# Weight pieces split by Pool, then by VectorE with four buffers of halves, then by Pool beside the routed units; the output begins as a copy of the input rows

**Trace summary.** How to read it: one execution, slowest core, us unless ns; L and a number is a source line. 1 busy time by engine, 2 the same in 40 slices (tenths; PEclk the granted TensorE clock), 3 DMA queues, 4 the chain that set the end, 5 groups by cost and what they waited for, 6 DMA issues and landing times.

```text
span 995.3 us, 21009 instructions
## 1 busy us (share of the span) xinstructions
PE 876.8 (88%) x8292; PEld 845.6 (85%) x8292; DVE 675.1 (68%) x1043; ACT 445.3 (45%) x879; POOL 489.5 (49%) x443
## 2 busy tenths in 40 slices
PE   2879856759578996999999999999999999999995
PEld 2768756659578996999999999999999999999995
DVE  6535465366353664888889898898898888883332
ACT  4657553424223442544535445354443544434441
POOL 4455670405775321255647546465455655554433
PEclk9989977969889998999999999999999999999998
DMA  9999976957999986547886775776877655673320
GB/s 316 125 370 366 376 256 230 232 185 130 166 175 199 267 298 234 213 128 262 239 282 176 228 257 125 253 233 153 266 195 259 226 153 175 162 215 67 57 31 1
DMA packets 98624, 206.00 MB, mean 207 GB/s; under 512 B 23952, under 2 KB 61344, under 8 KB 94432
## 3 DMA queue, kind: packets, MB, share of 16 engines
q1 hardware_dynamic: 55840, 100.14, 35.0%
q0 software_dynamic: 27968, 45.01, 21.4%
q10 hardware_dynamic: 14720, 59.52, 16.0%
HBM read 132.37 MB, written 78.26 MB: 212 GB/s over the span
## 4 chain that ended last, share of the span: by engine, by line
PE 83%; issue 7%; DMA 4%; DVE 3%; ACT 2%; SPq 0%; POOLq 0%; POOL 0%; ACTq 0%; DVEq 0%
PE ps_low L646 14%; PE ps_low L647 12%; PE ps_low L648 12%; PE ps_o L750 11%; PE ps_o L751 10%; PE ps_o L752 10%; PE ps_y L788 3%; PE ps_x L706 2%; PE ps_s L796 2%; DMA rec_d<-mem 1%; DMA b1f<-b 1%; PE ps_y L646 1%; PE ps_y L647 1%; PE ps_y L648 1%; PE ps_y L780 1%
## 5 line engine op out<-in xcount | busy, mean ns | idle before, releaser
L646 PE MATMUL ps_low<-xT_hi,wf 128*128 128x256 f32 x880 | 257.3, 292 | 64.6 <-issue 52.3
L584 ACT ACTIVATE g_sb<-ps_low,b1f 128x256 f32<-128x256 f32 x440 | 182.6, 471 | 230.3 <-PE ps_low L648 223.2
L428 POOL DMA_INDIRECT out<-yb,meta_all x78 | 149.2, 1913 | 237.4 <-DVE yb L1068 169.3
L750 PE MATMUL ps_o<-wf,g_hi 128*128 128x256 f32 x880 | 252.3, 287 | 0.8 <-DVE yb L1065 0.8
L647 PE MATMUL ps_low<-xT_lo,wf 128*128 128x256 f32 x880 | 252.5, 287 | 0.0
L648 PE MATMUL ps_low<-xT_hi,wf 128*128 128x256 f32 x880 | 252.5, 287 | 0.0
L751 PE MATMUL ps_o<-wf,g_hi 128*128 128x256 f32 x880 | 247.2, 281 | 0.0
L752 PE MATMUL ps_o<-wf,g_lo 128*128 128x256 f32 x880 | 247.0, 281 | 0.0
L646 PEld LDWEIGHTS ps_low<-xT_hi,wf 128*128 128x128 f32 x880 | 173.0, 197 | 69.7 <-issue 56.8
L647 PEld LDWEIGHTS ps_low<-xT_lo,wf 128*128 128x128 f32 x880 | 172.8, 196 | 0.0
L648 PEld LDWEIGHTS ps_low<-xT_hi,wf 128*128 128x128 f32 x880 | 172.4, 196 | 0.0
(11 more groups left out here) (180 smaller groups left out, 1335.6 us busy)
## 6 DMA issues: line engine op xcount, KB each, us to landing
wf<-wsp SPq DMA_DIRECT2D x64, 512.0 KB, 5.6
mem<-decay_d ACTq DMA_DIRECT2D x32, 1024.0 KB, 5.3
wsp<-hl SPq DMA_DIRECT2D x44, 512.0 KB, 5.9
rec<-rec_d ACTq DMA_DIRECT2D x32, 640.0 KB, 7.7
rec_d<-mem SPq DMA_DIRECT2D x8, 2048.0 KB, 9.1
mem<-w_all SPq DMA_DIRECT2D x44, 256.0 KB, 6.7
wsp<-hl POOLq DMA_DIRECT2D x20, 512.0 KB, 6.8
raw<-w_all POOLq DMA_DIRECT2D x28, 256.0 KB, 7.3
```

The lines of the kernel that those rows point to most:

```text
L428: pool.indirect_dma_start(out[:, :], id_of(k, h), yb[k % 2][:, h, :], None, bounds_check=TOK - 1, oob_is_err=False, compute_op=ALU.add)\
L584: act.activation(g_sb[:, j, :], low[:, j // 2, (j % 2) * U:(j % 2 + 1) * U], ACT.Gelu_apprx_tanh, bias=b1f[:, j:j + 1]).then_inc(gelu_done, 1)
L646: pe.matmul(dst, lh, rh, start=(k == 0), stop=False)
L750: pe.matmul(dst, g_hi[p][:, j, own], wh, start=(j == 0 and m == 0), stop=False)
```

**Old kernel.**

| what | before |
|---|---|
| device time, median of 3 runs (lowest, highest) | 993.37 us (988.49, 998.95) |
| the profiled execution: own time, span | 997.27 us, 995.3 us |
| mean granted clock of TensorE | 0.954 |
| PE busy | 876.8 us (88%) |
| DVE busy | 675.1 us (68%) |
| ACT busy | 445.3 us (45%) |
| POOL busy | 489.5 us (49%) |
| HBM read and written | 132.37 MB, 78.26 MB |

**Task.**

```python
x = L0_attn_x                                  # (8, 512, 256)
xn = _layernorm(x, axis=-1)
x = x + _L0_attn_ref(xn, ...) + _L0_ffn_ref(xn, ...)

def _L0_attn_ref(x, Wq, Wk, Wv, Wo, W_gamma, b_gamma, W_lambda, b_lambda):
    ...                                        # H = 16 heads of DK = 16; q, k, v of x; k over its norm
    rho = (1.0 - lam) * gamma                  # one decay for each head and step
    def step(S, inp):
        q_t, k_t, v_t, rho_t = inp
        r = rho_t[..., None, None]
        S = r * S + (1.0 - r) * jnp.einsum('bhv,bhk->bhvk', v_t, k_t)
        y_t = jnp.einsum('bhv,bhvk->bhk', q_t, S)
        return (S, y_t)
    ...
    return jnp.einsum('btd,ed->bte', out, Wo)

def _L0_ffn_ref(x, ...):                       # D_FF = 1024, N_EXPERTS = 8, TOP_K = 2
    ...
    comb = jnp.zeros_like(routing).at[jnp.arange(U)[:, None], sel_idx].set(sel_w)
    shared_out = _ffn(xf, shared_w1, shared_b1, shared_w2, shared_b2)
    def body(acc, params):
        w1, b1, w2, b2, we = params
        return (acc + we[:, None] * _ffn(xf, w1, b1, w2, b2), None)
    ...
    return (shared_out + acc).reshape(B, T, D)
```

**Change tried.** Three things are changed. First, no piece is split by DVE in units 0 to 4; in units 5 to 14 DVE splits 3 and 2 in turn, 25 in all, from four raw buffers into four buffers of halves, which lie in memory that attention uses later. Second, the last 19 pieces are split by Pool with its own two buffers in units 16 to 31, two in units 16, 19 and 22 and one in each other. Third, the output is no longer cleared by eight stores of SP: Pool copies x into it by one transfer before the units, and the shared result is written to SBUF without the row of x, in one operation where there were two. SP's stores of decays and products also come ahead of its first loads of pieces for DVE.

```diff
 
 
 SPLIT = 28
-SPLITS = (4, 2, 4, 2, 2) + (3,) * (NS - 6)
+SPLITS = (0,) * 5 + (3, 2) * 5
 AHEAD = 4
+BY_DVE = sum(SPLITS)
+SPLITS_POOL = (2, 1, 1, 2, 1, 1, 2, 1) + (1,) * 8
...
         raw_later = [mem[:, m * PW:(m + 1) * PW] for m in range(AHEAD)]
+        hl_later = [mem[:, (4 + 2 * m) * PW:(6 + 2 * m) * PW] for m in range(AHEAD)]
...
@@ -293,38 +300,35 @@
                 store_rec(j)
 
             def load_piece(n):
-                if n < PIECES * (NE + 1):
-                    wait(sp, w_split, max(SPLIT, n - AHEAD + 1))
-                    sp.dma_start(by_half(n, raw_later[n % AHEAD]), piece_of(n)).then_inc(later_in[n % AHEAD], 16)
-
+                if n < SPLIT + BY_DVE:
+                    k = n - SPLIT
+                    wait(sp, d_split, k - AHEAD + 1)
+                    sp.dma_start(by_half(n, raw_later[k % AHEAD]), piece_of(n)).then_inc(later_in[k % AHEAD], 16)
+
+            sp.wait_ge(rT_cleared, 1)
+            sp.dma_start(decay_d.rearrange("(g r) t -> r g t", g=NG), rTs.rearrange("p (g t) -> p g t", g=NG))\
+                .then_inc(rows_stored, 16)
+            sp.wait_ge(PT_ready, NG)
+            sp.dma_start(prod_d.rearrange("(g r) t -> r g t", g=NG), PTs.rearrange("p (g t) -> p g t", g=NG))\
+                .then_inc(rows_stored, 16)
             sp.wait_ge(rho_ready, 2)
             for n in range(SPLIT, SPLIT + AHEAD):
                 load_piece(n)
-            n = SPLIT
-            for i, pieces in enumerate(SPLITS):
-                if i == 1:
-                    sp.wait_ge(rT_cleared, 1)
-                    sp.dma_start(decay_d.rearrange("(g r) t -> r g t", g=NG), rTs.rearrange("p (g t) -> p g t", g=NG))\
-                        .then_inc(rows_stored, 16)
-                    sp.wait_ge(PT_ready, NG)
-                    sp.dma_start(prod_d.rearrange("(g r) t -> r g t", g=NG), PTs.rearrange("p (g t) -> p g t", g=NG))\
-                        .then_inc(rows_stored, 16)
-                for _ in range(pieces):
-                    sp.wait_ge(w_split, n + 1)
-                    sp.dma_start(wsp[(n - PIECES) // PIECES, n % PIECES], hl[n % 2][:, :].bitcast(F32)).then_inc(
-                        later_stored[n % 2], 16)
-                    load_piece(n + AHEAD)
-                    n += 1
-                if 5 <= i < 5 + B:
-                    own = slice(NC * (i - 5), NC * (i - 4))
-                    sp.dma_start(out_tiles[:, own, :], zeros[:, 0, :].unsqueeze(1).broadcast_to([P, NC, D])).then_inc(
-                        out_cleared, 16)
+            for n in range(SPLIT, SPLIT + BY_DVE):
+                k = n - SPLIT
+                sp.wait_ge(d_split, k + 1)
+                sp.dma_start(wsp[(n - PIECES) // PIECES, n % PIECES], hl_later[k % AHEAD]).then_inc(
+                    later_stored[k % AHEAD], 16)
+                load_piece(n + AHEAD)
 
             def piece_ready(n):
-                if n + PIECES < SPLIT:
-                    sp.wait_ge(w_stored[n % 2], 16 * (n // 2 + 1))
+                n += PIECES
+                k = n - SPLIT
+                if 0 <= k < BY_DVE:
+                    sp.wait_ge(later_stored[k % AHEAD], 16 * (k // AHEAD + 1))
                 else:
-                    sp.wait_ge(later_stored[n % 2], 16 * ((n + PIECES - SPLIT) // 2 + 1))
+                    s = turn_of(n)
+                    sp.wait_ge(w_stored[s % 2], 16 * ((s - PIECES) // 2 + 1))
 
 
...
-                if e == 1:
-                    sp.wait_ge(shared_done, NS)
-                else:
-                    sp.wait_ge(o_add, done)
+                sp.wait_ge(o_add, done)
...
@@ -357,26 +358,27 @@
 
         @block.gpsimd
         def _(pool):
-            def load_raw(n):
-                if n < SPLIT:
-                    wait(pool, w_split, n - 1)
-                    pool.dma_start(by_half(n, raw[n % 2][:, :]), piece_of(n)).then_inc(raw_in[n % 2], 16)
-
-            def split(n):
-                load_raw(n + 1)
+            def load_raw(s):
+                if s < PIECES * (NE + 1) - BY_DVE:
+                    n = s if s < SPLIT else s + BY_DVE
+                    wait(pool, w_split, s - 1)
+                    pool.dma_start(by_half(n, raw[s % 2][:, :]), piece_of(n)).then_inc(raw_in[s % 2], 16)
+
+            def split(s):
+                n = s if s < SPLIT else s + BY_DVE
+                load_raw(s + 1)
                 own = n >= PIECES
-                m = n - PIECES
-                to = hl[n % 2][:, :] if own else wf[:, n, :]
-                pool.wait_ge(raw_in[n % 2], 16 * (n // 2 + 1))
+                to = hl[s % 2][:, :] if own else wf[:, n, :]
+                pool.wait_ge(raw_in[s % 2], 16 * (s // 2 + 1))
                 if own:
-                    wait(pool, w_stored[m % 2], 16 * (m // 2))
-                pool.tensor_copy(to[:, 0:PW], raw[n % 2][:, :]).then_inc(w_cast, 1)
-                pool.wait_ge(w_cast, n + 1)
-                pool.tensor_tensor(to[:, PW:2 * PW], raw[n % 2][:, :], to[:, 0:PW].bitcast(F32), ALU.subtract)\
+                    wait(pool, w_stored[s % 2], 16 * ((s - PIECES) // 2))
+                pool.tensor_copy(to[:, 0:PW], raw[s % 2][:, :]).then_inc(w_cast, 1)
+                pool.wait_ge(w_cast, s + 1)
+                pool.tensor_tensor(to[:, PW:2 * PW], raw[s % 2][:, :], to[:, 0:PW].bitcast(F32), ALU.subtract)\
                     .then_inc(w_split, 1)
                 if own:
-                    pool.wait_ge(w_split, n + 1)
-                    pool.dma_start(wsp[m // PIECES, m % PIECES], to.bitcast(F32)).then_inc(w_stored[m % 2], 16)
+                    pool.wait_ge(w_split, s + 1)
+                    pool.dma_start(wsp[n // PIECES - 1, n % PIECES], to.bitcast(F32)).then_inc(w_stored[s % 2], 16)
 
             def scatter_tile(n):
                 for a in range(2):
...
                                    of_head[a * HH + h].unsqueeze(1).broadcast_to([NT, DK, P])).then_inc(prod_spread, 16)
-            tile = 0
+            pool.dma_start(out[:, :], x[:, :]).then_inc(out_cleared, 16)
+            tile, piece = 0, SPLIT
             for i in range(NU + 1):
                 if NS <= i + 2 < NU:
                     gather(i + 2)
@@ -460,8 +463,12 @@
                     for n in range(tile, min(tile + 4, NT)):
                         scatter_tile(n)
                     tile = min(tile + 4, NT)
+                if NS <= i < NS + len(SPLITS_POOL):
+                    for s in range(piece, piece + SPLITS_POOL[i - NS]):
+                        split(s)
+                    piece += SPLITS_POOL[i - NS]
                 if i == NS + 1:
-                    pool.wait_ge(out_cleared, 16 * B)
+                    pool.wait_ge(out_cleared, 16)
                 b, c = divmod(i - A0 - 1, NC)
...
                     act.wait_ge(rho_ready, 2)
-                    act.wait_ge(w_split, PIECES * (NE + 1))
+                    act.wait_ge(d_split, BY_DVE)
+                    for m in range(AHEAD):
+                        act.wait_ge(later_stored[m], 16 * ((BY_DVE - 1 - m) // AHEAD + 1))
                     act.wait_ge(rows_stored, 32)
                     act.wait_ge(prod_spread, 16 * H)
                     for q in range(2):
...
                     own = res[:, 2 * i:2 * i + 2, :]
-                    dve.tensor_tensor(own, own, out2, ALU.add).then_inc(o_add, 1)
-                    dve.wait_ge(o_add, i + 1)
-                    dve.tensor_tensor(own, own, bias, ALU.add).then_inc(shared_done, 1)
+                    dve.tensor_tensor(own, out2, bias, ALU.add).then_inc(o_add, 1)
                     return
                 k = i - NS
...
-                    dve.wait_ge(w_split, SPLIT)
-                of = raw_later[n % AHEAD]
-                dve.wait_ge(later_in[n % AHEAD], 16 * ((n - SPLIT) // AHEAD + 1))
-                if n < SPLIT + 2:
-                    dve.wait_ge(w_stored[m % 2], 16 * (m // 2))
-                else:
-                    dve.wait_ge(later_stored[n % 2], 16 * ((n - SPLIT) // 2))
-                dve.tensor_copy(hl[n % 2][:, 0:PW], of).then_inc(w_cast, 1)
-                dve.wait_ge(w_cast, n + 1)
-                dve.tensor_tensor(hl[n % 2][:, PW:2 * PW], of, hl[n % 2][:, 0:PW].bitcast(F32), ALU.subtract)\
-                    .then_inc(w_split, 1)
+            def split(k):
+                of, to = raw_later[k % AHEAD], hl_later[k % AHEAD]
+                dve.wait_ge(later_in[k % AHEAD], 16 * (k // AHEAD + 1))
+                wait(dve, later_stored[k % AHEAD], 16 * (k // AHEAD))
+                if k == 0:
+                    dve.wait_ge(rows_stored, 32)
+                dve.tensor_copy(to[:, 0:PW].bitcast(F32R), of).then_inc(d_cast, 1)
+                dve.wait_ge(d_cast, k + 1)
+                dve.tensor_tensor(to[:, PW:2 * PW].bitcast(F32R), of, to[:, 0:PW], ALU.subtract).then_inc(d_split, 1)
 
             def scores_low(t):
...
                 if i < len(SPLITS):
-                    for n in range(SPLIT + sum(SPLITS[:i]), SPLIT + sum(SPLITS[:i + 1])):
```

(32 more changed lines are left out.)

**After the run.** The kernel now needs 1.5% less time.

Over 20 runs each, the kernel after took 978.55 us (964.3 to 989.95) and the kernel before 989.59 us (982.37 to 998.95). The ratio of after to before is 0.9849, 95% interval 0.9818 to 0.9880: 1.5% faster. The forecast was 938 us, 5.5% faster, in a range of 922 to 962 us. The direction was right, the size was not. (The ratio leaves out the 9 slowest of the 20 runs of the kernel after as disturbed, while the medians hold all runs, and by them it is 1.1% faster.)

The account below looks back on a forecast made before the run. The prediction took DVE's waits for stores of halves, which delay TensorE in the shared units, as the bound. 993 - 66 (units) - 6 (first routed weights) + 8 (leftover store waits) + 9 (Pool's pieces) = 938 us, range 922 to 962.

Parts of the forecast that it names:

- Step 1: Shared units before attention: DVE waits 90.5 us for stores of halves, so TensorE stands 52.2 us before first layers.
- Step 2: Shared units, 149.98 to 369.02 us: nearly all of 66.5 us lost returns, less 8 us for leftover store waits.
- Step 3: First routed weights: SP, free earlier, issues them earlier; 6 of the 11.72 us at the b1f transfer come back.
- Step 4: Pool's 64 scatters, 81 us, start near 200; ready near 305 us, before the first routed unit's need near 315.
- Step 5: Routed units: Pool's 19 pieces may not all fit its waits of 6 us each; 9 us charged.
- The rival: 16 routed units: delayed Pool brings keys and gathers 5 us or more late each; with late scatter 1005 us; slower 0.03.
- The sum: Whole kernel: 993 - 66 - 6 + 8 + 9 = 938 us.

**Why the prediction was right in its direction and wrong in its size.**

**The main cause of the measured outcome.** With no splits of VectorE in the first five units, and 25 in all instead of 44, the stores of halves left TensorE's path, and this is the gain: VectorE's 90.5 us of waits for stores and TensorE's 52.2 us of stops before first layers are gone from the trace after. The four buffers of halves had no part in it that can be measured, as long as the rows have two buffers: with two, units 2 to 16 took 188.4 us, with four 194.0 us. What the later start, the smaller number, the output that is no longer cleared and the shorter sum of the shared result gave each, no run tells. The gain is small since two new costs took most of it, 44.5 us against the 66.6 us that units 2 to 16 had lost before. First, TensorE now stops for the rows of the next shared unit, whose loads the scatters and the copy into the output make late: units 2 to 16 took 194.0 us, where TensorE's own work takes 164.2 us. Second, the 19 pieces on Pool slow the routed units: units 17 to 36 took 310.2 us, before 295.5 us. With four buffers for the rows the kernel took 0.9624 of the time before instead of 0.9849; with Pool's pieces left out 0.9721; with both 0.9494, or 932.91 us in a session where the kernel before took 982.42 us.

The times of units are those of one profiled execution of each kernel, by which the change gained 22.1 us, where the ratio says 14.9 us; the execution profiled before was 7.7 us slower than its median, so the losses read from it are rather too large.

**Step 1, what bounded the kernel: right.** VectorE in program order, held by two buffers of halves, kept TensorE waiting in the shared units. All three signs went as they should: the store waits, the stops before first layers, and the 11.7 us interval of an undisturbed unit, which is the same in every run.

**Step 2, 66.5 us to be had, less 8 us for leftover store waits: this is the step that failed.** The size of the loss was read rightly. With four row buffers, units 2 to 16 took 167.0 us (151.6 to 318.6), 2.8 us above the bound. But in the kernel after 29.8 us stay, not 8, and they aren't store waits: VectorE has none left. The term was priced for the wrong transfer: it put 8 us on the stores and nothing on the loads of the rows. The trace of the kernel before had the price in it: row loads issued in its scatter stage took a median of 12.7 us to land. They were hidden there behind units of 15 to 21 us, but at 11.73 us a unit and with two buffers only some 10.5 us lie between issue and need. The cure of the first wait made the second. Of the 29.8 us about 10 are the copy's (with its rows cut from 4096 to 128, units 5 and 6 came after 12.1 and 11.8 us, not 18.1 and 15.8), and about 18 are the scatters' (with 2 of 64 left, units 8 to 16 took 11.7 us each and unit 16 came 18.2 us sooner). Only 19.8 us of the 29.8 stand in the trace as stops at the transposes; most of the rest fits the granted clock, 0.92 from 202 to 300 us where it is 1.00 without the stops, so by an estimate some 8 us of these 98.

**Step 3, 6 us at the first change of expert: right in kind, half in size.** The first routed unit's interval went from 22.0 to 19.1 us, 2.9 us. SyncE did issue the weights earlier, but the b1 transfer still took 10.34 us to land (before 11.72 us).

**Step 4, Pool's scatter chain fits narrowly: right.** It never held TensorE. In the kernel after it ran from 209.8 to 294.6 us, some 10 to 15 us behind the forecast, and unit 16 came later still, at 346.1 us. With four row buffers and without Pool's pieces it ran from 200.3 to 290.1 us, the first gather was issued at 306.0 us and unit 16 wanted its rows at 316.4 us: there it fitted narrowly.

**Step 5, 9 us for Pool's pieces beside routed units: right in kind, short by more than half.** From unit 17 to 36 it was 14.7 us in the profiled runs; leaving the pieces out gave back 13.5 of the 14.6 us between units 20 and 36. The way it works was only half foreseen. The prediction asked if a piece fits into Pool's idle time of 6 us a unit. Part of the price showed at a transfer: at the second change of expert the b1 transfer took 13.67 us, so that unit 21 took 22.1 us (without the pieces 8.9 and 15.4 us). The transfers of the pieces, 0.75 MB each, are a likely reason, for the DMA share in 400 to 650 us was 0.81 with them and 0.71 without, but no run had Pool's work without its transfers. And two operations of VectorE were slower beside Pool's pieces: its low halves took 1537 ns with them and 1239 ns without (1287 ns in the kernel before), the scaling of the results 522 ns and 351 ns, while its scans kept their 1.2 us. The Trainium skill, on its page "SBUF — State Buffer", says that VectorE and GpSimd share a pair of ports, which one of them holds for a whole instruction, and that an instruction of VectorE with two inputs in SBUF contends with one of GpSimd that reads SBUF. The low halves have two such inputs, and their 1537 and 1239 ns agree; the scans have two as well and took 1202 and 1215 ns. No run here tells the port from another cause.

**The rival, slower by late queries and gathers: it showed, but small.** Pool's late queries stopped TensorE for 3.1 us in the profiled run after. In the runs whose shared units were faster it was more, 15.5 us with four row buffers, most of it at two units (24 and 28 took 27.5 and 24.1 us, where 15.7 is usual), and none with four row buffers and without Pool's pieces. It never came near the 5 us in each of 16 units that "slower" would have needed. The 1005 us given for it were too few for its own terms: 938 us and 16 times 5 us are 1018 us.

**The sum.** With the two costs removed, the kernel took 0.9494 of the time before, 939.5 us on the scale of 989.6 us. The forecast of 938 us is thus the time of a kernel that pays for neither, and that is luck: the forecast had counted 8 + 9 = 17 us for the two, so its other terms come to 921 us. The two are worth 35 us by the ratios, and 45.6 us by the plain medians (978.55 and 932.91 us), which come from different sessions. The rest of the miss lies in the other terms: the sum started at 993 us, where 20 runs gave 989.59 us, the change of expert gave back 2.9 us and not 6, unit 2 came 2.3 us later than before, and the 66 us were read from an execution that was slow by 7.7 us.

**What to carry to other kernels.**

When a wait that stretches every unit is removed, take each load that was hidden behind the long unit, and hold its latency in that very stage (here 12.7 us) against the new interval (11.73 us) times its lead; a load whose latency is the longer of the two is the next wait, and more buffers for it may be worth more than the change itself (22 us here). More buffers for writes that aren't on the path put more transfers before the loads that are: two buffers of halves instead of four cost VectorE 45.6 us of waits and the kernel nothing measurable, as the row loads landed in 8.3 us instead of 12.0. Work that is moved beside a stage where TensorE has no slack costs more than the idle time of the engine that gets it tells (9 us were charged for Pool's pieces, 13.5 measured, and 22.0 once the shared units were faster), so look at its transfers and at VectorE's operations beside it too.

**What the runs showed of the hardware.**

Small scattered writes on Pool's queue slowed the transfers on both other queues that were in use, SyncE's and ScalarE's. Sixty-four scatters of 128 pairs of 8 bytes carry 64 KB in all. With 2 of them instead of 64 the stores of 512 KB landed in 4.4 us, not 12.3, and the loads of 256 KB in 4.2 us, not 12.0; the DMA share fell from 0.86 to 0.55 while the rate rose from 144 to 175 GB/s. The Trainium skill has on its page "DMA: Bandwidth & Descriptors" (Queues, rings and completion order) that each DMA engine serves its queues in turn, a packet at a time; the trace agrees, in that loads on ScalarE's queue and stores on SyncE's were late by about the same 8 us for writes on Pool's. The same page (Specifications) puts the least size for full rate at 512 bytes, below which a write costs a read as well; that this is the reason here, no run shows.

A long transfer on one queue delayed loads on another: beside the copy, 4 MB read and 4 MB written in 34.1 us, a row load of 256 KB took 16.93 us and the median of three such loads was 14.4 us. With the copy cut to 128 of its 4096 rows the median was 2.6 us.
